# Differential attention in a decoder kernel: the order of work within a slot, on TensorE, ScalarE and VectorE

## What was changed

Per slot, TensorE's list was: keys 0 and 1, mixes, keys 2 and 3, values, (d = 1: transpose of the next pair's tokens), scores, masks, (d = 1: output product). It becomes: keys 0 to 3, mixes, scores, values, masks, (d = 1: transpose, output product). The masks leave "scores" for a function of their own. The wait of values for the third key copy is gone, since scores ahead of it waits for all four. On ScalarE the last two key copies move ahead of the mix copies, and in d = 0 the first exponential moves ahead of the first key copy. On VectorE the sum of the low part and the reciprocal move ahead of the mix copies. No instruction is added or removed.

```diff
@@ -1180,6 +1180,9 @@
                     nc.tensor.matmul(ps_lo[L * q:L * (q + 1), 0:LO].rearrange("p (h t) -> p h t", h=HS),
                                      xT[:, b * S:b * S + L], keys[:, qi, :, b * S:b * S + L],
                                      start=True, stop=False)
+
+            def masks():
+
                 mask = tri[:, None, :].to_broadcast([P, HS, L])
                 nc.tensor.matmul(ps_hi[:, :].rearrange("p (h t) -> p h t", h=HS)[:, :, L:S], core.identb[:, :], mask,
                                  start=False, stop=True).then_inc(s_done, 1)
@@ -1192,31 +1195,30 @@
                     if have(i):
                         if d == 0:
                             pe.wait_ge(xT_ready, i + 1)
-                            key_bank(n, d, 0, k_copied, 4 * n)
+                        key_bank(n, d, 0, k_copied, 4 * n)
+                        if d == 0:
 
                             key_bank(n, d, 1, z_done, i - 1)
                         else:
-                            key_bank(n, d, 0, k_copied, 4 * n)
 
                             key_bank(n, d, 1, o_copied, n - 2)
+                        key_bank(n, d, 2, k_copied, 4 * n + 1)
+                        key_bank(n, d, 3, k_copied, 4 * n + 2)
                     if have(i, 1):
                         pe.wait_ge(rep_loaded[1 - par], 32 * (i + par) if isinstance(i, int) else 32 * i + 32 * par)
                         mixes(n - 2, d, 1 - par)
                     if have(i):
-                        key_bank(n, d, 2, k_copied, 4 * n + 1)
-                        key_bank(n, d, 3, k_copied, 4 * n + 2)
-                    if have(i, 1):
-                        if have(i):
-                            pe.wait_ge(k_copied, 4 * n + 3)
-                        else:
-                            wait(pe, o_copied, n - 3)
-                        values(n - 2, d)
-                    if d == 1 and more(i):
-                        transpose_x(i + 1)
-                    if have(i):
                         if d == 0:
                             pe.wait_ge(tri_done, 4)
                         scores(n)
+                    if have(i, 1):
+                        if not have(i):
+                            wait(pe, o_copied, n - 3)
+                        values(n - 2, d)
+                    if have(i):
+                        masks()
+                    if d == 1 and more(i):
+                        transpose_x(i + 1)
                     if d == 1 and have(i, 1):
 
                         pe.wait_ge(o_copied, 2 * i)
@@ -1256,14 +1258,19 @@
                 for d in range(2):
                     n = 2 * i + d
                     done = have(i, 1) if d == 0 else have(i)
+                    if done and d == 0:
+                        exps(n - 1, 1 - d, 0)
                     if have(i):
                         copy_keys(n, d, 0)
-                    if done:
+                    if done and d == 1:
                         exps(n - 1, 1 - d, 0)
                     if have(i):
                         copy_keys(n, d, 1)
                     if done:
                         exps(n - 1, 1 - d, 1)
+                    if have(i):
+                        copy_keys(n, d, 2)
+                        copy_keys(n, d, 3)
                     if have(i, 1):
 
                         act.wait_ge(mix_done, n - 1)
@@ -1272,9 +1279,6 @@
                             nc.scalar.activation(mix[:, q % 2::2, :, q // 2, :],
                                                  ps_mix[q][:, :].rearrange("p (f h l) -> p f h l", f=2, h=HS), ACT.Copy)\
                                 .then_inc(mix_act, 1)
-                    if have(i):
-                        copy_keys(n, d, 2)
-                        copy_keys(n, d, 3)
                     if have(i, 1):
 
                         act.wait_ge(o_done, n - 1)
@@ -1351,6 +1355,7 @@
                                                 ALU.mult).then_inc(y_done, 1)
                     if done:
                         sums(n - 1, 1 - d)
+                        sums_low(n - 1, 1 - d)
                     if have(i, 1):
 
                         dve.wait_ge(mix_done, n - 1)
@@ -1359,8 +1364,6 @@
                             nc.vector.tensor_copy(mix[:, q % 2::2, :, q // 2, :],
                                                   ps_mix[q][:, :].rearrange("p (f h l) -> p f h l", f=2, h=HS))\
                                 .then_inc(mix_dve, 1)
-                    if done:
-                        sums_low(n - 1, 1 - d)
                     if d == 0:
                         if have(i, 2):
                             dve.wait_ge(z_done, i - 1)
```

## The computation

```python
def _L1_attn_ref(x, Wq, Wk, Wv, Wo, lq1, lk1, lq2, lk2):
    b, s, h, dh = 64, 64, 16, 64
    q = (x @ Wq).reshape(b, s, 2, h, dh)      # k and v the same way
    ...
    lam = exp(dot(lq1, lk1)) - exp(dot(lq2, lk2)) + 0.8
    s1 = einsum('bshd,bthd->bhst', q[:, :, 0], k[:, :, 0]) / 8    # s2 with index 1
    a1 = softmax(where(causal, s1, -1e30))                        # a2 from s2
    o = einsum('bhst,bthd->bshd', a1, v[:, :, 0]) - lam * einsum('bhst,bthd->bshd', a2, v[:, :, 1])
    return (o.reshape(b, s, 1024) * 0.2) @ Wo
x = _layernorm(x + _L1_attn_ref(x, ...))
```

## Baseline

| | |
|---|---|
| profiled execution | 1788.39 us, span 1786.7 us |
| TensorE busy, whole span | 91% |
| this phase | about 462 to 1095 us of the span |
| 480 to 1085 us of the span: TensorE / VectorE / ScalarE / GpSimd busy | 604.99 / 422.97 / 295.92 / 199.66 us of 605.00 |
| granted TensorE clock there | 1.00 |
| one pair, from transpose to transpose of the tokens (894.37 to 914.35 us) | 19.98 us |
| start of the first mask to start of the output product (916.04 to 916.27 us) | 0.23 us |

### One profiled run, no edit

How to read it: one execution, slowest core, us unless ns; L and a number is a source line. 1 busy time by engine, 2 the same in 40 slices (tenths; PEclk the granted TensorE clock), 3 DMA queues, 4 the chain that set the end, 5 groups by cost and what they waited for, 6 DMA issues and landing times. The chain is left out here.

```text
span 1786.7 us, 51780 instructions
## 1 busy us (share of the span) xinstructions
PE 1628.2 (91%) x18030; PEld 1354.3 (76%) x18030; DVE 1189.6 (67%) x3409; ACT 910.7 (51%) x2614; POOL 670.7 (38%) x1071
## 2 busy tenths in 40 slices
PE   6997799778899999999999997699999999999485
PEld 4775688667677777777777775599999999999354
DVE  4886588667466677766776676357777767776444
ACT  4775477533344544454545453365556556555131
POOL 2665365401133333333332333133444344434245
PEclk9999799889899999999999999799999999999798
DMA  1111512111101100110001000311111111111221
GB/s 51 46 43 33 172 54 58 37 39 56 26 22 30 30 24 24 28 31 24 24 25 32 26 24 22 85 54 48 49 58 58 48 48 58 58 51 45 71 83 50
DMA packets 156933, 82.28 MB, mean 46 GB/s; under 512 B 17561, under 2 KB 154059, under 8 KB 156464
## 3 DMA queue, kind: packets, MB, share of 16 engines
q1 hardware_dynamic: 149728, 71.35, 14.4%
q10 hardware_dynamic: 5072, 6.66, 1.1%
q0 software_dynamic: 2048, 3.15, 0.5%
HBM read 61.03 MB, written 21.27 MB: 46 GB/s over the span
## 5 line engine op out<-in xcount | busy, mean ns | idle before, releaser
L1135 PE MATMUL bank<-diff_xT,diff_w_score 128*128 128x128 f32 x2048 | 259.1, 280 | 0.8 <-ACT diff_xT L1239 0.8
L1135 PEld LDWEIGHTS bank<-diff_xT,diff_w_score 128*128 128x128 f32 x2048 | 241.7, 193 | 22.4 <-issue 20.6
L1246 ACT ACTIVATE diff_keys<-bank 128x512 f32<-128x512 f32 x256 | 152.4, 595 | 165.5 <-PE bank L1135 165.5
L1903 POOL TENSOR_TENSOR lat_prob<-lat_prob,lat_inv_sum 128x512 f32<-128x512 f32 x128 | 133.6, 1044 | 218.0 <-DVE lat_inv_sum L1816 202.5
L1429 POOL TENSOR_TENSOR diff_prob<-diff_prob,diff_inv_sum 128x512 f32<-128x512 f32 x64 | 67.2, 1050 | 379.7 <-DVE diff_inv_sum L1333 379.7
L1720 ACT ACTIVATE lat_prob<-bank,lat_neg_max 128x128 f32<-128x128 f32 x512 | 180.5, 372 | 1.0 <-DVE lat_neg_max L1838 1.0
L1731 ACT ACTIVATE lat_query<-bank 128x512 f32<-128x512 f32 x128 | 76.4, 597 | 175.6 <-PE bank L1614 175.6
L1644 PE MATMUL bank<-lat_catT,lat_query 128*128 128x128 f32 x1024 | 142.4, 282 | 3.9 <-ACT lat_query L1731 3.9
L1614 PE MATMUL bank<-lat_catT,lat_w_score 128*128 128x128 f32 x1024 | 139.7, 280 | 2.9 <-DVE lat_mask_bias L1877 0.8
L1644 PEld LDWEIGHTS bank<-lat_catT,lat_query 128*128 128x128 f32 x1024 | 125.2, 193 | 15.9 <-issue 10.6
L1614 PEld LDWEIGHTS bank<-lat_catT,lat_w_score 128*128 128x128 f32 x1024 | 126.0, 194 | 5.6 <-issue 4.0
(11 more groups left out here) (306 smaller groups left out, 3669.0 us busy)
## 6 DMA issues: line engine op xcount, KB each, us to landing
lat_c_rep<-cat SPq DMA_DIRECT2D x128, 128.0 KB
diff_x_rep<-stage SPq DMA_DIRECT2D x128, 32.0 KB, 1.7
lat_c_t<-cat SPq DMA_DIRECT2D x32, 128.0 KB, 2.1
exp_w<-in_L_ffn_w_dram SPq DMA_DIRECT2D x16, 256.0 KB, 3.4
expert_rows<-lat_zeros SPq DMA_DIRECT2D x4, 548.0 KB, 10.1
exp_rows<-expert_rows SPq DMA_DIRECT2D x8, 274.0 KB, 4.4
self_x_t<-in_x_dram SPq DMA_DIRECT2D x32, 64.0 KB, 1.8
self_x_res<-in_x_dram SPq DMA_DIRECT2D x32, 64.0 KB, 2.0
```

Of the source, the lines that this page charges most:

```text
L1135: last = nc.tensor.matmul(ring[(k + d) % 2][:, j * P:(j + 1) * P], w_score[:, H1 * (k // 2) + HS * d + 4 * (k % 2) + j, :], xT[:, :], star ...
L1246: nc.scalar.activation(keys[:, k // 2, 4 * (k % 2):4 * (k % 2) + 4, :].rearrange("p h t -> p (h t)"), ring[(k + d) % 2][:, :], ACT.Copy).t ...
L1903: nc.gpsimd.tensor_tensor(prob[:, q, :, :], prob[:, q, :, :], inv_sum[:, q, :, None].to_broadcast([P, 4, T]), ALU.mult)\
```

## A guess before measuring

TensorE, busy throughout at full clock, was taken to bound the phase. Losses of 0.8 to 1.0 us a pair less 0.35 gave about 0.5, 16 us over 32 pairs, so 1804 us; predicted 1803, range 1780 to 1818.

## On the chip

New time over old: 1.0078, so slower.

The kernel after takes 1803.55 us, the median of four runs (1800.42 to 1806.75), against 1788.97 us for the kernel before in the same comparison. The ratio is 1.0078, with a 95% interval of 1.0064 to 1.0092: slower by 11 to 16 us.

A forecast was written before the change was run, and what follows sets the result against it.

The forecast's parts named there:

- The output product's wait: At the pair's end, the output product waits for the copy of the values, masks and transpose covering 0.49: about 0.3 us.
- The ring of key banks: In the key runs, bank 2 waits for bank 0's copy: 0.1 to 0.2 us a slot lost, more in d = 1.
- The wait of values for the token products' copies: Behind the scores, values need the mix copies, which take 1.43 us, as the scores do: 0.1 us a slot lost.
- The gain from fewer changes of tiling: In TensorE's list, about three fewer changes a pair at 0.1 to 0.13 us each: some 0.35 us a pair saved.
- the prediction's strongest way to a faster kernel: Hand-offs nearly free beyond the copies, each tiling change avoided worth 0.2 us: phase 0.4 us a pair shorter, 1776 us; faster 0.24.
- a loss on VectorE: Mix copies and transpose end a slot later, delaying the new pair's maximum and second key bank by up to 0.2 us.

## Afterwards

### Why the prediction was right in sum, and where its terms were off

The prediction was 1803 us, from 1780 to 1818; measured were 1803.55. The direction and the main mechanism were right: copies that had been hidden came due in front of TensorE. But three of its terms were off, and their errors cancelled, so that the closeness of the number is luck. (Its own sum, 0.5 us over 32 pairs, gives 1805, where it wrote 1804 and 1803.)

**The main cause.** The change moved values from in front of the scores to behind them. ScalarE needs about 0.45 us to be released after the last row of values starts and 0.60 us for the copy to oT, and the output product waits for that copy. Before, scores and masks (1.65 us) stood between values and product; after, only masks and transpose (0.34 us). TensorE waits 0.41 us and starts the product with an uncovered weight load, 0.10 us more: 0.51 us a pair, 16.3 us over 32 pairs. With that wait alone taken away (product in another PSUM bank, its wait at its fifth matmul) the kernel took 1787.8 us, 15.7 less than the changed kernel (14.3 by the ratios to the unchanged one) and level with the unchanged one. The same edit in the unchanged kernel moved nothing: 1790.45 against 1790.48 us.

**The output product's wait was under-sized.** The wait of the output product for ScalarE's copy of the values was put at 0.3 us a pair; it measured 0.51. The step that failed is the cover: the transpose was entered with 0.26 us, its pitch between values and scores. That pitch included the change to the tiling of the scores. Between masks and output product, which all use the array as 128 by 128, it takes 0.11 us. The weight load that stands bare after a wait, 0.10 us, was left out.

**The ring of key banks was right.** It was put at 0.1 to 0.2 us a slot, more in d = 1 behind the exponential. The keys took 3.81 us in d = 0 and 3.92 in d = 1, where 32 recorded matmuls at full pace and the change to mixes take 3.67: 0.14 and 0.25 us, 0.39 a pair. With the exponential of d = 1 behind the second copy, the keys there fell to 3.81 us too; the whole time, 1803.06 us, can't show so little.

**The wait of values for the token products' copies was probably right.** The prediction let the copies end 1.43 us after the run behind mixes begins, just when the scores would be over, and added 0.1 us a slot. In the changed kernel they end exactly 1.43 us after the scores' start (912.79 to 914.22), values start at 914.36, and the scores' stretch is 1.57 us: 0.14 us more than before, 0.29 a pair. A wait is likely, because values start 0.14 or 0.15 us after VectorE's copies in all 62 slots with complete rows, as they do at the end of the phase, where no scores stand ahead of them and the wait can't be doubted (1115.74 and 1115.89). With the masks put between scores and values the stretch was back at 1.44 us, but an added change of tiling took 0.09 back and the copy to oT was covered by 0.22 us less, so that the kernel took 1810.8 us. What it would cost to go from scores to values without a wait, no run shows; so the split of the 0.29 us stays open.

**The gain from fewer changes of tiling was probably under-sized.** Three fewer a pair were to save 0.35 us. The keys fell by 0.09 us a pair (7.82 to 7.73) although the ring added 0.39 to them, so 0.48 was saved there, 0.05 of it probably an old wait for VectorE; the transpose fell by 0.15. That is a gain of 0.58 us, less whatever part of the 0.29 above is the price of going from scores to values: between 0.29 and 0.58, an estimate from these rows. If a wait made up most of the 0.29, each change avoided was worth nearly 0.2 us, the price that the prediction's strongest way to a faster kernel had assumed. The prices that rows show singly are lower, because they leave out what comes later in the run: from the scores to the masks 0.11 us (the low scores take 0.44 us, half of the high ones' 0.88, but 0.55 up to the first mask, 906.31 to 906.86 in the kernel before), from the masks to values 0.09 (0.20 against 0.11). But a run of 16 keys behind mixes takes 0.10 us more than one behind masks (1.98 against 1.88). The Trainium skill, "TensorEngine Tiling (Array Packing)", Key Properties, says that changing the tiling mode drains TensorE. These boundaries agree that there is a price.

**VectorE did not delay the new pair.** Its copies and transpose were to end late and hold up the new pair's maximum and second key bank by up to 0.2 us. In the trace after, the maximum starts 0.32 us after the first mask's start, as in the trace before, and the wait of 0.05 us that the second key bank of d = 0 probably had for it was gone.

In sum, losses of 0.8 to 1.0 us less 0.35 were forecast, 0.5 net. Measured were 1.19 (product 0.51, ring 0.39, scores to values 0.29) less 0.63 (0.58 and the old wait for VectorE): 0.56 net, because an under-sized wait stood against an under-sized gain and a loss on VectorE that was not there. Of the operations that the change moved on ScalarE and VectorE, only the exponential of d = 1 was moved back alone; what the others did lies inside these terms.

### What to carry to other kernels

When work is moved, list for each consumer what stood between it and its producer, and price what stands there afterwards at the pitch that it has among its new neighbours. Where an engine is full, a change of order pays by the waits that it makes, and they can be bought back cheaply: a product that sums halves can start on the old half, if it writes to a bank that nobody is reading. Take the parts of such a change one at a time: the transpose alone made the unchanged kernel faster, 1781.4 us against 1790.5 (by 5 to 12 us), while the whole change lost 15. And when an edit is to tell two causes apart, count the changes of tiling that it adds itself: the masks put between scores and values took one delay away and paid for it with another, and its total looked as if nothing had been gained.

### What the runs showed of the hardware

**The size of a wait in the profile is not its cost.** The largest wait in the changed kernel, 31.2 us of weight loads for values (0.53 us each, put down to ScalarE, although VectorE's copies ended last), was covered by matmuls for most of its length: the stretch ahead of values grew by 0.14 us a slot. The smaller one of 7.3 us on the matmul row (0.25 us each) belonged to a loss of 16 us, 0.51 a pair.

**A stop of TensorE costs more than its length.** This is so in these fp32 runs. After the wait of the output product its second recorded matmul starts 0.10 us late, since the first weight load had not run ahead. The ring of key banks shows the same: in the changed kernel the recorded matmuls stand 0.11 us apart, but from the last of the second bank of d = 0 to the first of the third bank it is 0.15 (909.16 to 909.31), and to the next one 0.21 (909.52): 0.14 us in all for a stop of 0.04.

**One VectorE operation took 2.6 times as long while GpSimd worked.** The normalisation of the context rows, 128x128 fp32 in SBUF, in the groups of VectorE of the kernel before and of the kernel after (480 to 1085 us):

```profile
L1385 DVE TENSOR_SCALAR diff_ctx_n<-diff_ctx_t,diff_mean_var,diff_rstd 128x128 f32<-128x128 f32 x30 | 27.4, 914 | 3.6
```

```profile
L1388 DVE TENSOR_SCALAR diff_ctx_n<-diff_ctx_t,diff_mean_var,diff_rstd 128x128 f32<-128x128 f32 x29 | 10.0, 346 | 3.5
```

Before, it ran from 912.79 to 913.72, inside GpSimd's normalisation of the probabilities (912.59 to 914.21), and ended 0.08 us after the first of that one's two instructions; after, the normalisation was over at 922.03 and the operation ran at 923.67. All eight traces of this case agree, 30 or 31 of 32 times each: about 930 ns inside GpSimd's work, 346 outside. No run moved this operation alone. The Trainium skill, "GPSIMD Engine Reference", Specifications, gives the SBUF interfaces as shared with VectorE, with contention for instructions in a two-port mode or with two SBUF inputs; the two durations agree with that. It had no visible cost here: TensorE was busy for 604.99 of the 605.00 us.
